# Rounding the mask rows as GpSimd's first step, with their transfers ahead of the region table

### What is the reference?

```python
# block 1: attention over all pixels
attn = softmax(einsum('bci,bcj->bij', q, k), axis=-1)
x = gamma[0] * einsum('bcj,bij->bci', v, attn) + x
# block 2: attention over neighbours: a pixel sees only those one step away
adj = (di <= 1) & (dj <= 1) & ~((di == 0) & (dj == 0))
att = einsum('bkn,bkm->bnm', af, sf)
att = softmax(where(adj, att, NEG), axis=2)
h_s = einsum('bnm,bcm->bcn', att, xf)
...
# block 3: a gain by region of the spectrum
x = x + einsum('cm,bmhw->bchw', w_out, ifft2(fft2(x_proj) * gain))
```

### What does the change do?

GpSimd's step that rounds the mask table goes from the tenth place of its list to the first, and SyncE's step that issues the four transfers goes from the third place of its list to the first, ahead of the region table and of `row1.0.0`. Nothing else differs.

```diff
 POOL_STEPS = steps(
-    "normv.0.0 split.1.0 normv.0.1 split2.1.0 normv.0.2 normv.0.3 normv.1.0 qkdup.0.0 qkdup.0.1 nears.0.0 "
+    "nears.0.0 normv.0.0 split.1.0 normv.0.1 split2.1.0 normv.0.2 normv.0.3 normv.1.0 qkdup.0.0 qkdup.0.1 "
     "normv.1.1 normv.1.2 normv.1.3 split.2.0 split2.2.0 qkdup.1.0 qkdup.1.1 e1h.0.0 e1h.0.1 e1h.0.2 e1h.0.3 "
...
 SP_STEPS = steps(
-    "regin.0.0 row1.0.0 nearin.0.0 row1.1.0 regin.0.1 row2.0.0 row2.1.0 row1.2.0 row1.3.0 row2.2.0 row2.3.0")
+    "nearin.0.0 regin.0.0 row1.0.0 row1.1.0 regin.0.1 row2.0.0 row2.1.0 row1.2.0 row1.3.0 row2.2.0 row2.3.0")
```

### Where does the old version spend its time?

One profiled execution on the slowest core, in us unless ns is written; L12 is line 12 of the kernel. 1 busy time (PEld: TensorE's weight loads), 2 busy tenths in 40 slices (PEclk: granted clock), 3 DMA queues, 4 the chain that ended last, 5 costly groups with the idle time before them and its releaser, 6 DMA issues.

```text
span 309.8 us, 4290 instructions
## 1 busy us (share of the span) xinstructions
PE 268.4 (87%) x1391; PEld 171.5 (55%) x1391; DVE 219.8 (71%) x333; ACT 185.9 (60%) x355; POOL 110.1 (36%) x129
## 2 busy tenths in 40 slices
PE   8999999994039999899799999969999879589994
PEld 3856544572017776664368545547776556347462
DVE  3778498972048889666769886798789856825484
ACT  0784768883027777755558777778756637544521
POOL 2041050432012436876843030235266976500000
PEclk9999999998558999999999999998999999959998
DMA  5960000000000000001000000000000000000015
GB/s 177 298 201 2 0 1 1 2 7 23 26 12 2 0 1 2 1 0 49 2 0 0 4 0 0 4 1 0 1 3 0 0 2 1 2 3 1 0 67 208
DMA packets 4575, 8.54 MB, mean 28 GB/s; under 512 B 1250, under 2 KB 2018, under 8 KB 4554
## 3 DMA queue, kind: packets, MB, share of 16 engines
q1 hardware_dynamic: 4554, 8.27, 8.2%
HBM read 5.60 MB, written 2.10 MB: 25 GB/s over the span
## 4 chain that ended last, share of the span: by engine, by line
PE 63%; DVE 11%; POOL 7%; DMA 7%; ACT 4%; issue 4%; SPq 1%; DVEq 0%; POOLq 0%; ACTq 0%
PE psum L377 62%; DMA ks<-e1l 7%; POOL e1h L1101 3%; DVE e1l L931 2%; POOL ks L1083 1%; ACT e L711 1%; POOL prod L1094 1%; POOL prod L1087 1%; POOL qs L1080 1%; DVE zz L959 1%; DVE ecn L948 1%; ACT psum L702 1%; POOL xin L1105 1%; DVE zz L962 1%; SPq L365 1%
## 5 line engine op out<-in xcount | busy, mean ns | idle before, releaser
L1101 POOL CAST e1h<-e 128x1024 fp32r<-128x1024 f32 x32 | 39.1, 1222 | 59.5 <-ACT e L711 50.3
L931 DVE TENSOR_TENSOR e1l<-e,e1h 128x1024 fp32r<-128x1024 f32 x32 | 42.4, 1338 | 24.9 <-DMA ks<-e1l 17.9
L711 ACT ACTIVATE e<-psum 128x1024 f32<-128x1024 f32 x32 | 32.7, 1025 | 36.6 <-DVE e1l L931 28.8
L679 ACT ACTIVATE e<-psum,nmax 128x1024 f32<-128x1024 f32 x32 | 35.6, 1113 | 18.4 <-issue 8.9
L913 DVE TENSOR_REDUCE nmax<-psum 128x1 f32<-128x1024 f32 x32 | 38.6, 1220 | 8.2 <-PE psum L377 8.1
L878 DVE TENSOR_REDUCE nmax<-psum 128x1 f32<-128x1024 f32 x32 | 38.8, 1218 | 6.5 <-PE psum L377 5.9
L702 ACT ACTIVATE psum<-psum,nmax 128x1024 f32<-128x1024 f32 x32 | 34.8, 1088 | 6.7 <-DVE nmax L913 6.0
L377 PE MATMUL psum<-e1l,v1h 128*128 128x512 f32 x64 | 21.2, 415 | 16.2 <-DVE e1l L931 16.2
L377 PE MATMUL psum<-e,v0n 128*64 128x512 f32 x128 | 30.9, 605 | 0.0
L377 PE MATMUL psum<-ks,qs 96*128 96x512 f32 (+1 forms) x96 | 27.6, 390 | 3.1 <-ACT e L679 1.5
L377 PE MATMUL psum<-qs,ks 96*128 96x512 f32 (+1 forms) x96 | 27.2, 384 | 3.3 <-DMA qs<-row 1.8
(11 more groups left out here) (181 smaller groups left out, 493.1 us busy)
## 6 DMA issues: line engine op xcount, KB each, us to landing
out<-xin SPq DMA_DIRECT2D x8, 256.0 KB, 2.1
xin<-in_x SPq DMA_DIRECT2D x3, 512.0 KB, 6.8
twist<-in_twist_in SPq DMA_DIRECT2D x1, 768.0 KB, 8.8
zz<-in_region_in SPq DMA_DIRECT2D x2, 360.0 KB, 7.2
xin<-in_x SPq DMA_DIRECT2D x2, 256.0 KB, 2.8
untwist<-in_untwist_in SPq DMA_DIRECT2D x1, 512.0 KB, 8.4
e<-in_near_in SPq DMA_DIRECT2D x1, 272.0 KB, 9.4
rw<-in_rows_w SPq DMA_DIRECT2D x1, 256.0 KB, 2.8
```

Source lines behind the costliest of these rows:

```text
L679: inc(go(e0[:, E0_AT[b, i], :], t[:, :], ACT.Exp, bias=nmax0[z][:, i:i + 1], accum_out=sum0[z][:, i:i + 1]), "e0_ready", b)
L711: inc(go(e1[:, E1_AT[b, i], :], t[:, :], ACT.Exp), "e1_ready", b)
L931: inc(vec.tensor_tensor(e1l[:, EH_AT[b, i], :], e1[:, E1_AT[b, i], :], e1h[:, EH_AT[b, i], :].bitcast(F32), ALU.subtract), "e1l_ready", b)
L1101: done(gp.tensor_copy(e1h[:, EH_AT[b, i], :], e1[:, E1_AT[b, i], :]), "e1h_ready", b, i)
```

### How long did it take before?

| what | value |
|---|---|
| median of 3 runs | 313.34 us (313.33 to 314.95) |
| the profiled execution's own time | 311.66 us |
| its span in the trace | 309.8 us |
| TensorE busy | 268.4 us (87%) |
| VectorE busy | 219.8 us (71%) |
| ScalarE busy | 185.9 us (60%) |
| GpSimd busy | 110.1 us (36%) |
| chain that ended last: TensorE, VectorE, GpSimd, DMA | 63%, 11%, 7%, 7% |
| of which the transfers `ks<-e1l` | 7% |
| granted TensorE clock from 70 to 88 us, and from 88 to 98 us | 0.65, 0.60 |
| granted TensorE clock from 56 to 70 us, and from 98 to 122 us | 1.00 |

### What happened to the run time?

Run time went down by 5.7%.

The changed kernel takes 295.92 us (median of 4 runs, 294.51 to 297.05); the kernel before took 314.14 us beside it (median of 4: 313.33, 313.34, 314.95 and 345.54). The ratio is 0.9426, with a 95% interval of 0.9364 to 0.9488: about 18 us, or 5.7%, faster.

The account below looks back on a forecast made before the run. The prediction took VectorE's first e1l subtraction, idle 17.89 us for late mask transfers, to hold up the kernel. Taking 17.9 us for the wait and 0.5 us for the lowered clock from 313.34 gave about 294.9 us, range 293.0 to 297.2.

Parts of the forecast that it names:

- e1l: Buffer VectorE's first subtraction writes, whose memory holds the rounded mask rows; forecast to start at 71.40 us, not 89.29.
- The stage, 17.9 + 0.5 us: VectorE's first subtraction starts when its reduction ends, 17.9 us sooner; less time at the lowered clock gives 0.5 us more.
- The five matmul pairs at the lowered clock: After the wait, pairs take 1.22 us against 0.63: up to 3 us, counted as 0.5 for VectorE's backlog.
- The new head of GpSimd's list, nothing: Rounding the table first ends near 17.5 us; GpSimd's old first step waits until 18.56 us, so no cost.
- The slower outcome that the forecast allowed for: Table lands about 22 us, GpSimd delays first products 4 us, freed stage waits the same: about 317 us; slower 0.02.
- The transfers, over by 41 to 45 us: Mask transfers go out by about 20 us and land near 41 to 45, over 20 us before needed.
- All work behind shifts along.: Everything after the freed stage moves earlier by the full gain: 313.34 - 17.9 - 0.5 = about 294.9 us.

### Why was the prediction right, and where it was off?

The main cause of the 18 us: VectorE's first subtraction (`e1l`) stood idle for 17.9 us, waiting until four transfers of mask rows had left the memory that it writes, and TensorE, ScalarE and GpSimd stood idle with it. The changed lists issue these transfers at 16.6 to 20 us instead of 66.5 to 69 us, they are through at about 39 us, and the subtraction starts at 70.78 instead of 89.29 us. That it is this wait was shown by removing it in two other ways, with the order of work as before: with the rounded rows in memory of their own the kernel took 296.59 us, and with transfers of 32 rows in place of 29 it took 295.36 us, against 295.92 us for the change. Of the change's two moves SyncE's is the one that matters: alone it brought the kernel to 297.98 us, while GpSimd's move alone left the transfers at 66.5 us and the wait at 17.9 us, and took 311.50 us.

Point by point:

- **The stage, 17.9 + 0.5 us.** The forecast was that the subtraction could start when the reduction ahead of it ends, 17.9 us sooner, and that the half-speed clock after the idle time gave back 0.5 us more. Measured, as the lead of the changed kernel over the one before: 17.99 us gained at the subtraction, and another 0.40 us by VectorE's next copy of the softmax's shift at 90.32 us (a lead of 18.91 us there, against 18.51 us at the subtraction). The five matmul pairs at the lowered clock indeed cost little: VectorE, once it had started at 89.29 us, was busy 8.45 of the 8.71 us up to 98 us, so that TensorE's pace was not what held up that stretch.
- **The new head of GpSimd's list, nothing.** The forecast was that the mask table lands at about 16 us, so that the rounding ends before the old head could start. It was rounded from 15.51 to 16.60 us, and the old head waited another 1.44 us for its reciprocal. The slower outcome that the forecast allowed for, with the table landing at 22 us and another late operand behind the freed stage, did not come.
- **The transfers, over by 41 to 45 us.** The last mask row moved at 39.2 us, and the DMA share falls from 0.06 to 0.01 at 40 us. The forecast took the 21 us of these transfers as given; it did not see that they were this long because one of 16 DMA engines carried 29 rows (25 GB/s at a DMA share of 0.06), and that transfers of 32 rows, at 207 GB/s, would have needed no reordering. The region table, now behind them, landed 20.5 us after its issue in place of 11.0, still 80 us before its use at 121.5 us.
- **"All work behind shifts along."** This is the step that was off, by about 1.5 us. In the two profiled executions, which took 311.66 and 294.51 us, the gain came to 17.15 us and not to the 18.4 us of the forecast: the lead of 18.91 us shrank to 17.2 us by the end of the span, and nearly all of that in one place. The timeline of TensorE before, and then after, at the same two matmuls:

```profile
253.88 0.38 PE L377 MATMUL psum<-edge,beside 128*128 128x2 f32 x2 [1.29 <-POOL cgram L1094]
258.18 1.98 PE L377 MATMUL psum<-x,ecT 128*128 128x512 f32 x4 [0.40 <-ACT ecT L723]
```

```profile
235.15 0.38 PE L377 MATMUL psum<-edge,beside 128*128 128x2 f32 x2 [1.29 <-POOL cgram L1094]
241.00 1.98 PE L377 MATMUL psum<-x,ecT 128*128 128x512 f32 x4 [0.36 <-ACT ecT L723]
```

The windows between them, before and then after (TensorE's busy us first, the granted clock third from the end):

```profile
254.20:257.60 3.40, 3.40 (x23) 1.96 (x22) 2.16 (x10) 1.62 (x5) 0.32 (x1) 1.00 0.00 0
```

```profile
236.60:240.00 3.40, 3.40 (x12) 1.38 (x11) 1.77 (x7) 1.41 (x4) 0.45 (x1) 0.50 0.00 0
```

The lead goes from 253.88 - 235.15 = 18.73 us to 258.18 - 241.00 = 17.18 us. Both kernels come out of the same 1.29 us of idle time; then TensorE is granted 1.00 (2.4 GHz) in one and 0.50 (1.2 GHz) in the other, and starts 23 matmuls or 12 in the same 3.4 us. What decides which of the two gets the lower clock stays open.

That the median of 295.92 us came within about 1 us of the forecast 294.9 us is in part luck. The four runs of the changed kernel spread over 2.5 us, seven runs of the kernel before over 5 us (311.39 to 316.38), and the forecast started from a median of three, 313.34 us. Whether the stretch at the lower clock is also what parts the two medians was not shown.

### What carries over to other kernels?

Ask for every transfer how many DMA engines it gets: a DMA share of 0.06 at 25 GB/s was one engine of 16 here, and 32 rows in place of 29 were worth as much as moving the issue (295.36 and 295.92 us). A buffer that lies in the memory of another stage passes the lateness of its own transfer on to that stage: look for an engine that waits for something it does not read. A transfer that need not wait for the step ahead of it should not stand behind it in the issuing list, nor run where a small, urgent transfer comes behind it.

### What did the runs show of the hardware that was not expected?

Transfers of 29 rows of 4,352 bytes ran at 25 to 26 GB/s, one row at a time, four of them one after another for 21 us, while transfers of 32 rows had up to 16 rows under way at once and went at 207 GB/s. With SyncE's move alone, two small transfers issued behind those of 29 rows were held up by a single packet each: seven of eight moved at once, the eighth 2 us later. Those of 29 rows took nothing from the engines beside them: TensorE was busy 4.33 us of the 5 us from 70 to 75 us both with them (the rounded rows in memory of their own) and without (the changed kernel).

The granted clock differs between executions of the same kernel: with 32-row transfers one execution took 292.49 us at a mean granted clock of 0.974 and another 296.50 us at 0.957. With a spread of about 4 us between runs of one kernel, a difference of 1 or 2 us between two of these kernels is not shown by a few runs.
